# Joining a cross attention and a mixture of experts into one stage

### Which function is being tuned?

```python
x = x + _L1_attn_ref(_layernorm(x), ...)
x = x + _L1_xattn_ref(_layernorm(x), ctx_768, ...)      # 16 heads of 8, 77 keys a batch
x = x + _L1_ffn_ref(_layernorm(x), Wg, W1, b1, W2, b2)  # 8 experts, the best 2 of each row
...
# in _L1_ffn_ref, rows of all batches as T = 1024 rows
logits = xt @ Wg
gates = softmax(logits)
idx1 = argmax(gates);  logits2 = where(mask1 > 0, -inf, logits);  idx2 = argmax(logits2)
w1, w2 = gate1 / (gate1 + gate2 + 1e-9), gate2 / (gate1 + gate2 + 1e-9)
# place of a row in its expert by cumsum; rows beyond the capacity C are dropped
h = gelu(xe @ W1[e] + b1[e], approximate=False)
ye = h @ W2[e] + b2[e]
out = ye[idx1, pos1] * w1 * keep1 + ye[idx2, pos2] * w2 * keep2
```

### What does the change do?

The second cross attention takes the mixture as its follower, so both are one block with the same PSUM banks. The split weights of experts 0 and 1 are made by GpSimd at the start of the attention (`early`). Units are ordered (0, 0), (1, 0), (0, 1), (1, 1) as (expert, half) at first; hidden products, Gelus and splits of the first two run in the drain in place of most fillers. The routing has fewer instructions, and the output of unit 0 uses split operands. In the second self attention four copies (`repeated(1)`) go from ScalarE to VectorE. The high and low parts of h now lie in the buffers of the first mixture's weights.

```diff
             def _(pool):
                 pool.tensor_tensor(x_all[:, :, :], x_all[:, :, :], free(bo, [[0, B], [1, P]]),
                                    ALU.add).then_inc(S["with_bias"], 1)
+                if early is not None:
+                    early(pool)
...
-                if n in (QK_AT + 1, QK_AT + 2):
-                    repeated(1, REPEATED[2 * (n - QK_AT - 1):2 * (n - QK_AT - 1) + 2])
...
+                if n == QK_AT:
+                    repeated(1, REPEATED)
...
+        def early(pool):
+            pool.memset(one[:, :], 1.0).then_inc(S["zeroed"], 1)
+            pool.wait_ge(S["zeroed"], 1)
+            for j in range(2):
+                split_expert(pool, j, j, 0, first=True)
...
-                for b in range(B):
-                    mm = pe.matmul(lb[:, b, :], xnT_all[:, P * b:P * b + P], wg[:, :], start=True, stop=True)
-                mm.then_inc(S["logits_done"], 1)
-                keep_busy(pe, cb[1], tables, 4)
...
+                def beside(n):
+                    if n == 16:
+                        pe.wait_ge(x_at["shifted"], 4 * B)
+                        pe.transpose(b2_turned, b2[:, :], ident[0:E1, 0:E1]).then_inc(S["b2_done"], 1)
+                    if n == 17:
+                        keep_busy(pe, hb[0], tables, 4)
+                    if n in (18, 19):
+                        first_hidden(0, 2 * (n - 18), 2 * (n - 18) + 1)
+                    if n in (20, 22):
+                        first_hidden(1, n - 20, n - 19)
+                    if n == 23:
+                        logits_of(0)
+                    if n in (23, 25):
+                        pe.wait_ge(x_at["o_out"], 2 * B)
+                        keep_busy(pe, yb[1], tables, 5)
...
+                def rest():
+                    logits_of(1)
+                    pe.wait_ge(S["b2_out"], 1)
+                    output(0, 0, 0, 1, first=True)
+                    first_hidden(2, *range(NF))
+                    output(1, 1, 1, 2, first=True, halfway=positions)
+                    first_hidden(3, *range(NF))
+                    pe.wait_ge(S["gelu_done"], 3 * NF + 1)
+                    keep_busy(pe, hb[0], tables, 1)
+                    pe.wait_ge(S["split"], 5)
+                    for b in range(B):
+                        mm = pe.transpose(turned[:, P * b:P * b + P], parts[:, b, :], ident_bf[:, :])
+                    mm.then_inc(S["wT_turned"], 1)
+                    pe.wait_ge(S["wT_ready"], TURNED_SINCE + 1)
+
+                    for u in range(4):
+                        e, half = FIRST[u]
+                        weight_row(u, u, pick[:, e, :], half, first=True)
+                        if u == 1:
+                            keep_busy(pe, hb[0], tables, 3)
+                            output(2, 2, 0, 1)
...
+                def beside(n):
+                    if n == 17:
+                        x_high(0)
+                    if n == 18:
+                        act.preload_act_table(ACT.Gelu)
+                    if n in (19, 20):
+                        act.wait_ge(b1_landed[0], 16)
+                        gelu(0, 0, 0, 2 * (n - 19))
+                        gelu(0, 0, 0, 2 * (n - 19) + 1)
+                    if n in (20, 21):
+                        high(0, 0, 2 * (n - 20))
+                        high(0, 0, 2 * (n - 20) + 1)
+                    if n in (22, 23):
+                        act.wait_ge(b1_landed[1], 16)
+                        gelu(1, 1, 1, 2 * (n - 22))
+                        gelu(1, 1, 1, 2 * (n - 22) + 1)
+                    if n == 24:
+                        high(1, 1, 0)
+                        high(1, 1, 1)
+
+                def rest():
+                    act.preload_act_table(ACT.Exp)
+                    x_high(1)
+                    high(1, 1, 2)
+                    act.wait_ge(S["exp_ready"], 1)
+                    act.activation(gates[:, :, :], gates[:, :, :], ACT.Exp).then_inc(S["exp_done"], 1)
+                    high(1, 1, 3)
+                    act.preload_act_table(ACT.Gelu)
+                    gelus(2, 2, 0, 0, first=True)
...
+                def beside(n):
+                    if n == 17:
+                        dve.wait_ge(S["b2_done"], 1)
+                        dve.tensor_copy(b2T[:, :], b2_turned).then_inc(S["b2_out"], 1)
+                        x_low(0)
+                    if n in (21, 22):
+                        low(0, 0, 2 * (n - 21))
+                        low(0, 0, 2 * (n - 21) + 1)
+                    if n == 24:
+                        low(1, 1, 0)
+                        low(1, 1, 1)
+
+                def rest():
+                    dve.wait_ge(S["logits_done"], LOGITS_SINCE + 2)
+                    done(dve.tensor_copy(logits[:, :, :], lb))
...
+        cross_attention(1, loads, following=following, early=early)
```

More of the change, by code:

```diff
@@ L1912, in mixture1 @@
         parts = sb("parts", [P, B, CKV], BF16)
-        rest = sb("rest", [P, B, E0])
+        left = sb("rest", [P, B, E0])
         wT = sb("wT", [CKV, T], BF16)
-        landed = [top_sem(f"landed{j}") for j in range(2)]
-        b1_landed = [top_sem(f"b1_landed{j}") for j in range(2)]
+        h = [[sb(f"h{k}_{f}", [P, HALF])[:, :] for f in range(NF)] for k in range(2)]
+        h_hi, h_lo = ([[w[:, :, :, :].rearrange("p e k m -> p (e k m)")[:, HALF * (NF * k + f):HALF * (NF * k + f + 1)]
+                        for f in range(NF)] for k in range(2)] for w in (we_hi, we_lo))
+        cs = [sb(f"c{j}", [P, HALF]) for j in range(2)]
+        t = [sb(f"y{j}", [P, HALF]) for j in range(2)]
+        acc = sb("acc", [P, 2, HALF])
+        b2T = sb("b2T", [P, E1])
+        one = sb("one", [P, 1])
+        landed = [sem(f"landed{j}") for j in range(2)]
+        b1_landed = [sem(f"b1_landed{j}") for j in range(2)]
+        names = ("exp_ready", "exp_done", "step", "cast_done", "pos_done", "w1_split", "w2_split", "hi_done", "lo_done",
+                 "b2_done", "b2_out", "zeroed", "h_done", "gelu_done", "c_done", "c_out", "y_done", "scaled", "added",
+                 "turn_done")
+        S = {n: sem(n) for n in names} | routing
         def load(sp, j, e):
@@ L1931, in loads @@
                 load_bias(sp, e, e)
[L1932 to L1949, removed]
-            turned = cb[0][0:CKV, :].bitcast(BF16)
[L1951 to L1958, removed]
@@ new lines, in split, with split_expert @@
+        def split(pool, hi, lo, full, done, count):
+            pool.tensor_tensor(hi, full, free(one[:, :], [[0, FF]]), ALU.mult).then_inc(done, 1)
+            pool.wait_ge(done, 2 * count + 1)
+            pool.tensor_tensor(lo, full, hi.bitcast(F32), ALU.subtract).then_inc(done, 1)
+        def split_expert(pool, e, j, lot, first=False):
+            pool.wait_ge(landed[j], 32 * (lot + 1))
+            if not first:
+                pool.wait_ge(S["h_done"], NF * (2 * (e - 1) + 1 - j))
+            split(pool, w1_hi[j][:, :], w1_lo[j][:, :], w1[j][:, :], S["w1_split"], e)
+            if not first:
+                pool.wait_ge(S["y_done"], 2 * (e - 1) + 1 - j)
+            split(pool, *(k[j][:, :, :].rearrange("p f d -> p (f d)") for k in (w2_hi, w2_lo, w2)), S["w2_split"], e)
@@ new lines, in early, with following, sync @@
+        def early(pool):
[3 more added lines that the diff above has]
+                split_expert(pool, j, j, 0, first=True)
+        def following(st, banks, x_at):
+            hb = [banks["score"][0], banks["score"][2], banks["turn"][0], banks["turn"][1]]
+            yb = [banks["score"][1], banks["pv"]]
+            cb = [banks["y"], banks["back"]]
+            lb = cb[0][:, 0:B * E1].rearrange("p (b e) -> p b e", b=B)
+            b2_turned = yb[0][:, B * E1:B * E1 + E1]
+            pos1, pos2 = (cb[1][:, B * E1 * k:B * E1 * (k + 1)].rearrange("p (b e) -> p b e", b=B) for k in range(2))
+            turned = cb[0][0:CKV, :].bitcast(BF16)
+            def sync(sp):
@@ L1986, in weight, with logits_of, hidden @@
-                def weight(u, k, row, first=False):
-                    half = k % 2
+                def logits_of(half):
+                    pe.wait_ge(x_at["xT_out"], B + 4 * half + 4)
+                    pe.wait_ge(x_at["x_out"], 2 * B)
+                    for b in range(4 * half, 4 * half + 4):
+                        mm = pe.matmul(lb[:, b, :], xnT_all[:, P * b:P * b + P], wg[:, :], start=True, stop=True)
+                    mm.then_inc(S["logits_done"], 1)
+                def hidden(u, f, j, half, first=False):
+                    part = slice(HALF * half, HALF * half + HALF)
+                    if not first or u >= 1:
+                        pe.wait_ge(S["gelu_done"], NF * (u - 1) + f + 1)
+                    product(hb[f], w1_hi[j][:, P * f:P * f + P], w1_lo[j][:, P * f:P * f + P],
+                            x_hi[:, part], x_lo[:, part]).then_inc(S["h_done"], 1)
@@ new lines, in first_hidden @@
+                def first_hidden(u, *of_f):
+                    e, half = FIRST[u]
```

(235 more changed lines are left out.)

122 lines of the change are left out of this document (38 added, 84 removed).

### Where does the old version spend its time?

How to read it: one execution, slowest core, us unless ns; L and a number is a source line. 1 busy time by engine, 2 the same in 40 slices (tenths; PEclk the granted TensorE clock), 3 DMA queues, 4 the chain that set the end, 5 groups by cost and what they waited for, 6 DMA issues and landing times. The chain is left out here.

```text
span 556.6 us, 9788 instructions
## 1 busy us (share of the span) xinstructions
PE 499.6 (90%) x3268; PEld 358.3 (64%) x3268; DVE 378.3 (68%) x897; ACT 329.9 (59%) x747; POOL 227.3 (41%) x249
## 2 busy tenths in 40 slices
PE   3879999899689998999989899878999987999995
PEld 1546676577436666888866686643667555777774
DVE  4388777878746746776878444663675278788875
ACT  2557776577447764556563534221767175998983
POOL 2768830000144653666766634330012462544320
PEclk9999999999989999999999969986999987999998
DMA  6733310000010001344310000011000001211101
GB/s 188 200 78 87 85 30 2 1 2 1 1 58 2 1 2 60 126 123 137 126 43 0 2 1 0 2 33 44 1 1 2 1 1 38 64 52 38 38 0 38
DMA packets 23458, 23.75 MB, mean 43 GB/s; under 512 B 3419, under 2 KB 17557, under 8 KB 23317
## 3 DMA queue, kind: packets, MB, share of 16 engines
q1 hardware_dynamic: 22560, 22.58, 13.9%
q10 hardware_dynamic: 852, 0.60, 0.4%
HBM read 22.56 MB, written 0.61 MB: 42 GB/s over the span
## 5 line engine op out<-in xcount | busy, mean ns | idle before, releaser
L2214 DVE TENSOR_TENSOR e_h_lo<-e_h,e_h_hi 128x512 fp32r<-128x512 f32 x60 | 50.8, 877 | 15.4 <-ACT e_h_hi L2075 15.4
L1219 POOL TENSOR_TENSOR c_late<-c_late 128x512 f32<-128x512 f32 x32 | 42.6, 1332 | 28.8 <-ACT c_late L1163 25.1
L2071 ACT ACTIVATE e_h<-e_h,m_b 128x512 f32<-128x512 f32 x64 | 43.6, 687 | 10.9 <-PE e_h L1972 10.9
L514 ACT ACTIVATE a_p<-a_s,a_m 128x128 f32<-128x128 f32 x128 | 49.4, 390 | 0.0
L2075 ACT ACTIVATE e_h_hi<-e_h 128x512 fp32r<-128x512 f32 x64 | 38.5, 632 | 0.0
L1169 ACT ACTIVATE e_h_hi<-c_late 128x512 fp32r<-128x512 f32 x34 | 21.5, 632 | 27.0 <-DVE c_late L1278 19.5
L2113 POOL TENSOR_TENSOR m_w_hi<-m_w,e_one 128x512 fp32r<-128x512 f32 x16 | 17.8, 1114 | 44.3 <-PE e_y L1972 28.2
L1284 DVE TENSOR_TENSOR e_h_lo<-c_late,e_h_hi 128x512 fp32r<-128x512 f32 x34 | 24.0, 707 | 16.4 <-ACT e_h_hi L1169 13.4
L919 POOL TENSOR_TENSOR rstd<-var,eps_pow 128x1 f32<-128x1 f32 x16 | 9.0, 561 | 62.2 <-DVE var L890 62.2
L577 DVE SCALAR_TENSOR_TENSOR a_s<-a_score,a_bias 128x512 f32<-128x512 f32 x32 | 22.1, 689 | 18.0 <-PE a_score L413 17.8
L647 POOL TENSOR_TENSOR rstd<-var,eps_pow 128x1 f32<-128x1 f32 x8 | 4.6, 576 | 72.2 <-DVE var L613 72.2
(11 more groups left out here) (364 smaller groups left out, 1469.4 us busy)
## 6 DMA issues: line engine op xcount, KB each, us to landing
c_late<-spread SPq DMA_DIRECT2D x32, 256.0 KB, 3.2
m_w<-in_L_ffn_W SPq DMA_DIRECT2D x16, 256.0 KB, 3.0
a_raw<-in_experts SPq DMA_DIRECT2D x17, 192.0 KB, 2.3
a_wkv<-in_L_attn_Wkv SPq DMA_DIRECT2D x2, 512.0 KB, 5.6
a_reversed<-scratch SPq DMA_DIRECT2D x4, 256.0 KB, 5.3
a_pick_f<-in_pick SPq DMA_DIRECT2D x1, 768.0 KB
x_all<-in_x SPq DMA_DIRECT2D x2, 256.0 KB, 4.7
a_wq<-in_L_attn_Wq SPq DMA_DIRECT2D x1, 512.0 KB, 5.9
```

Source lines behind the costliest of these rows:

```text
L514: done = act.activation(p[g % 3][:, h, :], s[g % 3][:, h, :], ACT.Exp, bias=m[g % 3][:, h:h + 1], accum_out=r[g % 3][:, h:h + 1])
L1219: pool.tensor_tensor(gc[k % 2][:, :], g[u % 2][:, :], c[k % NC][:, :], ALU.mult).then_inc(S["weighted"], 1)
L2071: act.activation(h[half][f], hb[f][:, :], ACT.Gelu, bias=b1[j][:, f:f + 1]).then_inc(S["gelu_done"], 1)
L2214: dve.tensor_tensor(h_lo[half][f][:, :], h[half][f], h_hi[half][f][:, :].bitcast(F32), ALU.subtract).then_inc(S["lo_done"], 1)
```

### How fast was the old version?

| | |
|---|---|
| median of 3 runs | 552.94 us (551.53 to 556.58) |
| the profiled execution: its time, its span | 558.34 us, 556.6 us |
| TensorE, matmuls | 499.6 us busy, 90% of the span |
| VectorE | 378.3 us, 68% |
| ScalarE | 329.9 us, 59% |
| GpSimd | 227.3 us, 41% |
| mean granted clock of TensorE | 0.96 of full speed |

### What did the forecast say?

TensorE bounds the unchanged later-expert loop, so gains come before the first weight row, where it waits for VectorE's routing: 4 + 3 + 8 = 15 us, less 3 and 1, net 11 us: 542 us, range 536 to 548.

### What happened to the run time?

Faster: a run takes 3.8% less time than it did.

| | before | after |
|---|---|---|
| median of the executions | 554.76 us (551.53 to 558.55) | 536.22 us (532.19 to 540.44) |
| ratio, 95% interval | | 0.9623 (0.9563 to 0.9683) |
| span of the profiled execution | 556.6 us | 535.4 us |
| TensorE busy, matmuls | 499.6 us, 90% | 485.6 us, 91% |
| ScalarE busy | 329.9 us, 59% | 330.3 us, 62% |

The kernel is faster by 3.8%, about 20.9 us (0.0377 x 554.76), nearly twice the 11 us forecast. The medians as they stand differ by 18.5 us; the ratio leaves out one execution of the new kernel, at 540.44 us, that was in a slower state.

A forecast was written before the change was run, and what follows sets the result against it.

The forecast's parts named there:

- Routing starts sooner: Between the cross attention's last transpose and the routing: the 5.9 us start delay falls to about 2 us, 4 us saved.
- Shorter routing: Logit copy to last part, 15.4 us: faster steps give 4 us, removed instructions 1.2, added subtractions cost 2.1; 3 us saved.
- Units done ahead: Before the weight rows: two more hidden units and one more output unit, 36 matmuls, take 8 us off TensorE's later work.
- Longer drain: In the drain: some 15 us of unit work on ScalarE and VectorE, in order with its copies, costs 3 us.
- Early splits: In the first attention steps: splits made early slow VectorE, costing 1 us.
- The strongest way to the other side: Inserted units' waits hold up each remaining batch, stretching the drain 20 us, to 558 us; slower by over 1%: chance 0.04.

### Why was the prediction wrong?

The direction was right, and the sum for the stage that it looked at was near, but the gain was nearly twice the 11 us forecast. The median of 536.22 us stands at the very edge of the range of 536 to 548 us, and only because the kernel before measured 554.76 us beside it; 0.9623 of the 552.94 us that the forecast started from are 532.1 us. The step that failed is the sentence that the gain must come from the stretch between the last turned rows of the cross attention and the first weight row. It left a part of the same diff without a term: in the second self-attention, four copies go from ScalarE to VectorE.

**The main cause.** The gain has two parts. Joining the stages is the larger: with the four copies put back on ScalarE and the rest of the change kept, the kernel took 544.52 us, a ratio of 0.9788 to before, or 11.8 us; the forecast had 11. The copies are the part that was missed: moved alone, with nothing else changed, they brought 550.54 us, a ratio of 0.9887, or 6.3 us (2.0 to 10.5). The two ratios multiplied give 0.9677, against 0.9623 (0.9563 to 0.9683) for the whole change, which is inside the interval; nothing further is needed to explain it.

**What the copies did.** On ScalarE they stood in order between the copies and exponentials of the running steps, and ended at 317.24 us. TensorE had stopped for 2.15 us for them and then ran at a granted clock of 0.50 and 0.64 in the next 16 us. VectorE does the same four copies in 1.39 us at a place where it waited for TensorE anyway. From the value product of batch 3 to that of batch 6 the profiled executions took 22.45 us with the copies on ScalarE, 13.75 us with them on VectorE, and 16.05 us with them on ScalarE but the wait filled with nine idle matmuls, at a clock of 1.00. So in these traces 2.3 us are the lateness itself and the rest is the clock. The Trainium skill, page "TensorE: Matmul & The Clock Gate", section "What's actually happening", says that the gate sets TensorE's clock by how busy it has been recently; the traces agree as far as that the clock fell behind the wait and did not fall when the wait was filled: two traces show the one, one trace the other. How much clock it costs on average stays open: 6.4 us in the profiled execution of before, 1.5 us in one of the new kernel with the copies put back and the same wait, and the filled wait was worth 2.8 us (0 to 5.6) in timed runs. The mean granted clock of whole executions fits this: with only the copies moved it was 0.966 to 0.970 in all four, while the kernel before had 0.954 to 0.960 in eleven of thirteen and 0.970 in the other two, which took 550.94 and 552.30 us. No trace of those two was kept, so it is not shown that their clock stayed up in this stretch.

**Where it could have been read.** The page of before showed the drop: the clock row has a 6 in the slice from 320 to 334 us, between slices of 9.

```profile
PEclk9999999999989999999999969986999987999998
```

The wait bore the label "issue", which names no engine. The copies were in the diff, and their line ended 0.11 us before TensorE went on.

**Routing starts sooner, 4 us forecast: 3.7 us.** From the last transpose to the logit copy, 5.9 us became 2.2. Right.

**Shorter routing, 3 us forecast: 4.0 us.** 15.4 us became 11.4. The steps that took about 1 us beside GpSimd's splits, such as the compare at 1.02 us, take 0.2 us now where they are left. That this is GpSimd's doing is shown by putting idle instructions of the same kind beside the routing of the new kernel: it grew from 11.4 to 18.0 us, a mask step from 0.23 to 0.83 us and a cast from 0.20 to 1.05 us, and the kernel took 547.06 us, about 10 us more. The Trainium skill, page "SBUF — State Buffer", section "SBUF: two separate sides", calls the port pair that the two engines share "an exclusive lock, not a bandwidth split"; the rows agree, since the slowed 128x64 steps took 0.58 to 1.09 us, at most about one GpSimd instruction (12.34 us for ten), and a reduction with one operand stayed at 0.22 us.

The term left out two things that nearly cancel. In the kernel before, VectorE also waited 0.96 us for the position product, and that wait is gone; in the new kernel the next expert's split, on GpSimd, meets the end of the routing. VectorE of before, then VectorE and GpSimd of the new kernel:

```profile
458.81 0.22 DVE L2192 SCALAR_TENSOR_TENSOR m_t<-e_weight,m_mask 128x64 f32<-128x64 f32 x1 [0.96 <-PE e_y L2030]
```

```profile
442.63 0.96 DVE L2276 TENSOR_TENSOR m_g<-m_g,m_den 128x8 f32<-128x8 f32 x2
...
443.89 0.94 DVE L2282 TENSOR_TENSOR m_comb<-m_t,m_g 128x64 f32<-128x64 f32 x1
```

```profile
442.33 1.04 POOL L1948 TENSOR_TENSOR m_w_hi<-m_w,m_one 128x512 fp32r<-128x512 f32 x1 [7.67 <-DMA m_w<-in_L_ffn_W]
443.45 1.30 POOL L1950 TENSOR_TENSOR m_w_lo<-m_w,m_w_hi 128x512 fp32r<-128x512 f32 x1
```

The same steps took 0.37 and 0.23 us in the run with the idle instructions, where they came after GpSimd's work. So about 1.3 us of the new routing are still lost to GpSimd, by an estimate from these rows.

**Units done ahead, 8 us forecast: 6.5 us.** From the first weight row to the end, 92.7 us became 86.2. The missing 1.5 us are seen in TensorE's timeline: the first matmul behind the weight rows comes 1.97 us after them in place of 0.47, for three fillers and then 0.72 us of waiting for unit 0's sum on VectorE. The clock is hardly a part of the difference: TensorE ran the first products at the lower of its two levels in both kernels. The first product of before, then busy times of before and of the new kernel (third from the end stands the granted clock, 0.50 in both):

```profile
464.39 0.99 PE L1970 MATMUL e_h<-m_x_hi,m_w_hi 128*128 128x512 f32 x1
```

```profile
464.00:466.00 2.00, 2.00 (x5) 1.38 (x6) 2.00 (x2) 1.09 (x2) 1.58 (x1) 0.50 0.00 0
```

```profile
452.00:454.00 2.00, 2.00 (x6) 1.54 (x6) 1.97 (x4) 0.76 (x2) 0.00 (x0) 0.50 0.00 0
```

**Longer drain, 3 us against: 1.9 us. Early splits, 1 us against: none.** The way from the cross attention's first matmul to its last transpose grew from 67.3 to 69.3 us. GpSimd was through with the splits at 377.1 us, and the scores of the next steps came no later: from the first matmul to the fourth half batch's scores (389.25 and 379.71 us) there are 16.2 us before and 15.7 after. VectorE's score steps there read PSUM and took 0.80 us beside the splits as well as behind them.

Added up, 3.7 + 4.0 + 6.5 - 1.9 are 12.3 us; the way from the last part of the routing to the first weight row grew by 0.1 us, and what is left is, but for rounding, the 12.1 us by which the joined stage is shorter. That the forecast's 11 us came so near is in part luck: its terms missed by 0.3 to 1.5 us, some each way. The strongest way to the other side, a drain 20 us longer, did not come about: the inserted units took the place of fillers.

### What carries over to other kernels?

Give every part of a diff a term, the small one in another stage as well: four copies on a busy in-order engine made the matmul engine wait for 2.15 us, and the clock behind it could cost more than the wait. Where a wait is labelled with no engine, look for the instruction on any engine that ends just before it, and look at the granted clock of the next stretch. Beside a chain of small VectorE instructions, keep GpSimd free of work on SBUF: there most steps with two operands in SBUF took 0.6 to 1.1 us in place of 0.22.

### What did the runs show of the hardware?

- The same wait of 2.15 us was followed by half clock of very different length: 0.50 and then 0.64 over 16.0 us in one execution, 0.70 over 5.7 us and then full clock in another.
- A cast with one operand in SBUF was held up beside GpSimd like the steps with two operands (1.05 us against 0.20), while a reduction (0.22 us) and a copy out of PSUM (0.23 us) were not.
- The value product of batch 3 came between 308.89 and 314.20 us in the profiled executions of the kernels here, though the program ahead of it is the same but for the four copies; two kernels that both have them on VectorE lie 3.9 us apart there (310.33 and 314.20 us). So a few us between two single spans need not come from a change, while the same stretch took 13.75 or 13.76 us in each of the three executions with the copies on VectorE.
